# A one-core adaLN block with routed experts: own result buffers for the drain's blocks, block tables off the staging tile, and less row work on VectorE

## The edit

- `YS` and `Ids` get 16 buffers for the early blocks; the second eight of `YS` lie in the tile `QB`, which phase 2 no longer needs then. Early blocks no longer wait for `ysc`; late ones wait as before.
- The scratch of both tables moves from `Stage` to `Xh`. `early_table` waits for the last transposition of phase 1 in place of `w_lo`.
- The modulation rows of all batches are made once, in the prologue, on 8 partitions: a new matmul, an ACT copy, six VectorE instructions after the first norm. Per batch a matmul with a 0/1 matrix `PickB` spreads the rows over the partitions. `output` and `row_gates` go.
- `modulate` writes its sum straight into both copies in `HR` (one instruction of 1024 elements in place of one of 512) and writes the row numbers; VectorE's `rows` and `logits` go. It stays on POOL, but for the last batch.
- `counts` becomes one scan over 40 elements.
- ACT makes relu(-(gate)) and abs(gate) from PSUM, in place of the gate and its abs; VectorE's sum has two inputs and the running sum subtracts.
- In the drains, POOL's scatter of batch 7 goes ahead of the scatter of block 6; VectorE's slots of batch 7 and the late tables go one block earlier.

```diff
-        Ids = [sb(f"Ids{r}", [P, BH, 2], U32) for r in range(TURN)]
+        Ids = [sb(f"Ids{r}", [P, BH, 2], U32) for r in range(EB)]
-        SilB = sa("SilB", [P, P])
+        PickB = sa("PickB", [B, P])
+        RowsAll = Wmod[0:B, 0:4 * D].rearrange("b (j d) -> b j d", j=4)
-        Le = Stage[:].rearrange("p a n -> p (a n)")[:, 0:2 * LATE * E]...
+        Le = Xh[:].rearrange("p c d -> p (c d)")[:, 0:2 * LATE * E]...
+        YS += [QB[:].rearrange("p h t -> p (h t)").rearrange("p (r h d) -> p r h d", h=BH, d=D)[:, r] for r in range(EB - TURN)]
+        def slot_of(j, r):
+            return j if is_early(j) else r
+        def slot_free(eng, j, r, turn):
+            if not is_early(j):
+                wait(eng, f"ysc{r}", (turn - EB // TURN + 1) * (16 * BH))
...
         def modulate(eng, ops, b, u):
-            wait(eng, "rows_fin", b + 1)
+            wait(eng, "rows", b + 1)
             ops.tensor_tensor(H2[:], H2[:], Rows[u][:, 2:3, :].to_broadcast([P, C, D]), ALU.mult).then_inc(s["h2"], 1)
             wait(eng, "h2", 2 * b + 1)
-            ops.tensor_tensor(H2[:], H2[:], Rows[u][:, 1:2, :].to_broadcast([P, C, D]), ALU.add).then_inc(s["h2"], 1)
+            wait(eng, f"scat{u}", (b - u) * (16 * TOP * C // 2))
+            h2 = H2[:].rearrange("p (o c) d -> p o c d", o=1).to_broadcast([P, TOP, C, D])
+            shift = Rows[u][:, 1:2, :].rearrange("p (o c) d -> p o c d", o=1).to_broadcast([P, TOP, C, D])
+            ops.tensor_tensor(HR[u][:, :, :, 0:D], h2, shift, ALU.add).then_inc(s["h2"], 1)
+            ops.tensor_copy(HR[u][:, :, :, D:D + 1]....bitcast(I32), Place[:, b, :, :]).then_inc(s["row_id"], 1)
...
# POOL
-                     "p2_project:7 0-5 p3_scatter:6 p3_rows:7 6 p3_scatter:7 7-15", early,
+                     "p2_project:7 0-5 p3_scatter:6 p3_rows:7 p3_scatter:7 6-15", early,
# ACT
+            act.wait_ge(s["rows_all_ps"], 1)
+            nc.scalar.copy(Wmod[0:B, 0:4 * D], psO[0:B, :]).then_inc(s["rows_all"], 1)
-                nc.scalar.activation(GL[:], pjA[:], ACT.Identity, bias=Gb[:]).then_inc(s["gl_sb"], 1)
+                nc.scalar.activation(GL[:], pjA[:], ACT.Relu, bias=NegGb[:], scale=-1.0).then_inc(s["relu"], 1)
+                nc.scalar.activation(Ln1[:], pjA[:], ACT.Abs, bias=Gb[:]).then_inc(s["gl_sb"], 1)
-                nc.scalar.activation(Ln1[:], GL[:], ACT.Abs).then_inc(s["abs1"], 1)
# VectorE: norm1 of batch 0 is followed by all_rows
+            def all_rows():
+                dve.wait_ge(s["rows_all"], 1)
+                gates, sg, ab = RowsAll[:, 0:4:3, :], Sgn[:, 0:2, :], Sgn[:, 2:4, :]
...                                          # the five instructions of output and row_gates
+                dve.wait_ge(s["proj_in"], 96)
+                v.tensor_scalar(NegGb[:], Gb[:], -1.0, None, ALU.mult).then_inc(s["neg_b"], 1)
-            def rows(b, u):
-            def logits(b, u):
...
             def counts(b, u):
-                v.tensor_copy(Count[:, 0, :], Count[:, C, :]).then_inc(s["carry"], 1)
-                for c in range(C):
-                    v.tensor_tensor(Count[:, c + 1, :], Count[:, c, :], Sel[:, c, :], ALU.add).then_inc(s["count"], 1)
+                v.tensor_copy(Sel[:, :, 0:1], Count[:, :, C:]).then_inc(s["carry"], 1)
+                v.tensor_tensor_scan(flat(Count), flat(FromCarry), flat(Sel), 0.0, ALU.mult, ALU.add).then_inc(s["count"], 1)
...
             def early_table():
-                dve.wait_ge(s["w_lo"], E)
+                dve.wait_ge(s["xT1"], B)
...
-                "p1_stats+1 p2_mask0+0 p1_norm+1 p2_mask1+0 p2_state+0 p3_stats-1 p2_rows+0 p2_rowgates+0 "
-                "p3_norm-1 p2_mask2+0 p3_places-1 p2_mask3+0 p1_loggates+1 p1_sums+1 p3_rows-1 "
+                "p1_stats+1 p2_mask0+0 p1_norm+1 p2_mask1+0 p2_state+0 p3_stats-1 "
+                "p3_norm-1 p2_mask2+0 p2_mask3+0 p1_loggates+1 p1_sums+1 "
...
-                     "9 p3_slots:7 p3_softmax:7 10 table2 11 table3 12 table4 13-15", early,
+                     "p3_slots:7 p3_softmax:7 9 table2 10 table3 11 table4 12-15", early,
# PE
+            mm(psO[0:B, :], SilC[:], Wmod[:, 2 * D:6 * D], start=True, stop=True).then_inc(s["rows_all_ps"], 1)
-                mm(psT[:], SilB[:], Wmod[:, 2 * D:6 * D], start=True, stop=True).then_inc(s["rows_ps"], 1)
+                mm(psT[:], PickB[:], Wmod[0:B, 0:4 * D], start=True, stop=True).then_inc(s["rows_ps"], 1)
-                    ins = nc.tensor.transpose(psT[:, c * P:(c + 1) * P], H2[:, c, :], Id[:])
+                    ins = nc.tensor.transpose(psT[:, c * P:(c + 1) * P], HR[u][:, 0, c, 0:D], Id[:])
```

More of the change, by code:

```diff
@@ L470, in scatter @@
             def scatter(b, u):
-                wait(pool, "held", b + 7 if last(b) else b + 6 if isinstance(b, int) and b == EARLY else b)
+                wait(pool, "held", b + 6 if isinstance(b, int) and b >= EARLY else b)
                 wait(pool, "slotu", b + 1)
-                wait(pool, "row_h", TOP * b + TOP)
+                wait(pool, "h2", 2 * b + 2)
                 wait(pool, "row_id", b + 1)
@@ L639, in gb_rows @@
             def gb_rows(b, u):
-                wait(act, "rows_fin", b + 1)
+                wait(act, "rows", b + 1)
                 nc.scalar.copy(GBr[:, b, :], Rows[u][:, 3, :]).then_inc(s["gb_row"], 1)
@@ L678, in c @@
                 wait(act, "y_ps", j + 1)
-                wait(act, f"ysc{r}", turn * (16 * BH))
+                slot_free(act, j, r, turn)
                 wait(act, "ids", j + 1)
+                to = slot_of(j, r)
                 y = bank_y(j, r)[:, 0:BT].rearrange("p (h d) -> p h d", h=BH)
                 for half in range(BH):
-                    nc.scalar.activation(YS[r][:, half, :], y[:, half, :], ACT.Copy,
-                                         scale=Ids[r][:, half, 1:2].bitcast(F32)).then_inc(s["ys"], 1)
+                    nc.scalar.activation(YS[to][:, half, :], y[:, half, :], ACT.Copy,
+                                         scale=Ids[to][:, half, 1:2].bitcast(F32)).then_inc(s["ys"], 1)
             step, early_blocks = block_pipeline(a, b, c)
@@ L763, in norm1 @@
                 norm(b, 0, X[:, b, :, :], Xh, names1)
+                if isinstance(b, int) and b == 0:
+                    all_rows()
             def stats2(b, u):
@@ L882, in project @@
                 wait(dve, "x2", b)
-                wait(dve, "rows_used", b + 1)
+                wait(dve, "rows", b + 1)
                 v.tensor_tensor(At, psO[:].rearrange("p (c d) -> p c d", c=C), Rows[u][:, 0:1, :].to_broadcast([P, C, D]),
@@ L887, in project @@
                     add_attention(dve, v, b)
-            def rows(b, u):
-                wait(dve, f"scat{u}", (b - u) * (16 * TOP * C // 2))
-                v.tensor_copy(HR[u][:, :, :, D:D + 1].rearrange("p k c o -> p k (c o)").bitcast(I32), Place[:, b, :, :]).then_inc(s["row_id"], 1)
-            def logits(b, u):
-                wait(dve, "h2", 2 * b + 2)
-                for k in range(TOP):
-                    v.tensor_copy(HR[u][:, k, :, 0:D], H2[:]).then_inc(s["row_h"], 1)
             def logits_copy(b, u):
@@ L1058, in a @@
                 wait(dve, "xt_ps", j + 1)
-                wait(dve, f"ysc{r}", turn * (16 * BH))
-                v.tensor_copy(Ids[r][:], XR[r % RING][:, :, D:RW].bitcast(U32)).then_inc(s["ids"], 1)
+                slot_free(dve, j, r, turn)
+                v.tensor_copy(Ids[slot_of(j, r)][:], XR[r % RING][:, :, D:RW].bitcast(U32)).then_inc(s["ids"], 1)
                 wait(dve, "xt_hi", j + 1)
@@ L1090, in _ @@
                      p1_keysend=keys_end, p2_silu=scores, p2_mask0=part(masked, 0),
-                     p2_mask1=part(masked, 1), p2_state=state, p2_rows=output, p2_rowgates=row_gates,
+                     p2_mask1=part(masked, 1), p2_state=state,
                      p2_mask2=part(masked, 2), p2_mask3=part(masked, 3),
                      p2_squares=rms, p2_rms=rms_norm, p2_project=project, p3_stats=stats2, p3_norm=norm2,
-                     p3_places=rows, p3_rows=logits, p3_logits=logits_copy, p3_rank=rank, p3_counts=counts,
+                     p3_logits=logits_copy, p3_rank=rank, p3_counts=counts,
                      p3_softmax=softmax, p3_slots=slots)
```

83 lines of the change are left out of this document (42 added, 41 removed), and 6 rows, old and new, of the table min_val.

## The program it belongs to

```python
mod = (silu(c) @ wmod).reshape(8, 6, 1, 128)
sa, ca, ga, sb, cb, gb = (mod[:, i] for i in range(6))
ga = (2 * (ga >= 0) - 1) * maximum(abs(ga), 0.25)      # gb likewise
h = layernorm(x) * (1 + ca) + sa
# attention: q, k, v = h@Wq, h@Wk, h@Wv;  g = log_sigmoid(h@w1@w2 + gk_b) / 16
#   per head a state S = exp(g_t) S + k_t v_t^T, o_t = q_t S; rms norm, silu gate, Wo
x = x + ga * attention(h)
h = layernorm(x) * (1 + cb) + sb
# router: softmax over 8 logits, top 2; out = sum over the two of
#   weight * (gelu(h @ w1[e].T) @ w2[e].T)
x = x + gb * experts(h)
```

## The kernel as it stood

| | us |
|---|---|
| median of 3 runs (503.63 to 506.3) | 504.85 |
| the profiled execution: time | 506.09 |
| the profiled execution: span | 504.3 |
| busy in the span: PE | 384.7 |
| busy: VectorE (DVE) | 338.8 |
| busy: ScalarE (ACT) | 272.2 |
| busy: GpSimd (POOL) | 250.0 |

### One profiled run, no edit

How to read it: one execution, slowest core, us unless ns; L and a number is a source line. 1 busy time by engine, 2 the same in 40 slices (tenths; PEclk the granted TensorE clock), 3 DMA queues, 4 the chain that set the end, 5 groups by cost and what they waited for, 6 DMA issues and landing times.

```text
span 504.3 us, 8593 instructions
## 1 busy us (share of the span) xinstructions
PE 384.7 (76%) x2306; PEld 315.4 (63%) x2307; DVE 338.8 (67%) x871; ACT 272.2 (54%) x583; POOL 250.0 (50%) x271
## 2 busy tenths in 40 slices
PE   3839689598688688698698565799996999999500
PEld 1216376485465555475475455699996999999500
DVE  2345668798999998999999935766773334444067
ACT  2574675846845846736737710556663565565300
POOL 4021132446346357256266261235778888876642
PEclk9968879769798799779779775789999999999955
DMA  7600000001001001001001002011234322221085
GB/s 215 213 0 22 1 0 22 0 18 48 0 23 42 0 23 42 0 26 37 0 27 47 1 32 53 22 54 44 82 111 128 102 73 82 73 66 46 7 328 171
DMA packets 27633, 28.79 MB, mean 57 GB/s; under 512 B 4525, under 2 KB 22336, under 8 KB 27472
## 3 DMA queue, kind: packets, MB, share of 16 engines
q1 hardware_dynamic: 23056, 19.92, 13.2%
q0 software_dynamic: 4544, 8.47, 5.2%
HBM read 16.62 MB, written 12.67 MB: 58 GB/s over the span
## 4 chain that ended last, share of the span: by engine, by line
PE 51%; DVE 20%; issue 12%; ACT 10%; POOL 3%; DMA 2%; SPq 2%; DVEq 0%; ACTq 0%; POOLq 0%
PE ps L1292 11%; PE ps L1164 5%; PE ps L1180 4%; PE ps L1278 4%; PE ps L1280 3%; PE ps L1279 3%; PE ps L1149 3%; PE ps L1178 2%; PE ps L1131 2%; DVE KT L813 2%; ACT L585 2%; DVE Xh L910 2%; ACT L577 2%; PE ps L1128 2%; PE ps L1135 2%
## 5 line engine op out<-in xcount | busy, mean ns | idle before, releaser
L490 POOL DMA_INDIRECT expert_out<-YS,Ids x78 | 82.7, 1060 | 23.4 <-issue 21.2
L1292 PE MATMUL ps<-W,G 128*128 x624 | 77.1, 278 | 0.0
L480 POOL DMA_INDIRECT expert_rows<-HR,SlotI x64 | 64.6, 1009 | 20.8 <-issue 20.8
L1292 PEld LDWEIGHTS ps<-W,G 128*128 128x128 f32 x624 | 74.4, 195 | 0.0
L668 ACT ACTIVATE G<-ps 128x512 f32<-128x512 f32 x78 | 46.4, 599 | 9.1 <-PE ps L1280 4.0
L1278 PE MATMUL ps<-XThi,W1b 128*128 128x256 f32 x156 | 48.7, 312 | 2.4 <-DVE XTlo L1063 1.4
L1057 DVE CAST W1b<-W 128x1024 fp32r x39 | 27.7, 711 | 32.7 <-PE ps L1280 28.1
L684 ACT ACTIVATE YS<-ps,Ids 128x128 f32<-128x128 f32 x78 | 24.4, 365 | 45.4 <-PE ps L1292 44.2
L1280 PE MATMUL ps<-XThi,W1b 128*128 128x256 f32 x156 | 45.5, 292 | 0.0
L1279 PE MATMUL ps<-XTlo,W1b 128*128 128x256 f32 x156 | 45.4, 291 | 0.0
L1149 PE MATMUL ps<-Wvg,HT 128*128 128x512 f32 x64 | 36.0, 691 | 12.1 <-ACT Sg L583 12.1
(11 more groups left out here) (207 smaller groups left out, 873.3 us busy)
## 6 DMA issues: line engine op xcount, KB each, us to landing
XR<-expert_rows SPq DMA_DIRECT2D x39, 130.0 KB
Y<-expert_out SPq DMA_DIRECT2D x8, 512.0 KB, 7.0
Stage<-in_w1T SPq DMA_DIRECT2D x8, 256.0 KB, 2.8
W<-in_w2T SPq DMA_DIRECT2D x1, 2048.0 KB, 8.6
out<-X SPq DMA_DIRECT2D x8, 256.0 KB, 2.6
expert_out<-YS,Ids POOLq DMA_INDIRECT x78, 2.4
expert_rows<-PadRow SPq DMA_DIRECT2D x9, 130.0 KB, 2.9
expert_rows<-HR,SlotI POOLq DMA_INDIRECT x64, 2.3
```

The costliest lines, as they stand in the source:

```text
L480: nc.gpsimd.indirect_dma_start(rows_dram, bass.IndirectOffsetOnAxis(ap=SlotI[u][:, k, c:c + 1], axis=0), HR[u][:, k, c, :], None, bounds_c ...
L490: nc.gpsimd.indirect_dma_start(y_dram, bass.IndirectOffsetOnAxis(ap=Ids[r][:, half, 0:1], axis=0), YS[r][:, half, :], None, bounds_check=T ...
L1292: ins = mm(bank_y(j, r)[:, half * D:(half + 1) * D], G[r % 2][:, k, t], w2, start=(k == 0), stop=(k == KH - 1))
```

## Timing with the edit

The kernel now needs 3.2% less time.

The kernel after takes 489.5 us (median of 4 runs, 487.44 to 489.59), the kernel before on the same chip 505.58 (503.63 to 506.42): ratio 0.9677, 95% interval 0.9646 to 0.9707. Forecast were 490.3 us and a range of 480 to 498. So the two profiles, one execution each, overstate the gain by some 2.7 us. Medians and ratios are of runs within 1.5% of the kernel's fastest, which leaves out one run, of e4 (490.92 us).

The account below looks back on a forecast made before the run. Bound: a chain of waits per turn through ACT's table loads, VectorE, PE and a late mask, not VectorE's busy share. +1.2 - 4.0 - 10.3 - 1.5 = -14.6 from 506.09 gives 491.5, 490.3 us against the median; range 480 to 498.

Parts of the forecast that it names:

- prologue: Start of the kernel: new matmul and ACT copy delay the first batch, the gate's earlier Abs gives 0.6 back; +1.2 us.
- turns: Full turns: mask waits 2 x 0.9, part of 1.56, counts 2 x 0.5, a little late norm; -4.0 us.
- early table: Drain: the table no longer waits for the low part, so state and output matmuls come earlier; -10.3 us.
- hole, buffers: Between early and late blocks: slots and tables one block earlier bring PadAt forward; -1.5 us of a 4.2 us hole.
- The second bound: Drain: the prediction is wrong if the block pipeline starts later than 10 us after the state of batch 7.
- The first sign: Turns: the prediction is wrong if PE's transposition waits for POOL in most turns.
- VectorE's row numbers go: the masks' waits come off: Turns: without the 1.09 us instruction the mask comes earlier; PE's waits of 1.56 and twice some 0.9 us go.
- rival that POOL takes the mask's place: Turns: POOL's wider sum is last in every turn, so the turns gain nothing; 494.3 us, chance 0.25.
- counts: 0.5 where VectorE is last, in two turns of five: Turns: one scan for four additions saves 0.5 us between key product and state in two turns of five, else 0.
- the 1.56 us: Turn from 127.17: PE's whole mask wait, most of it lost again as the transposition and matmuls would not fit.
- the rival with VectorE as the bound: Turns: all work VectorE is rid of comes off, some 4.4 us per turn; 472 us, chance 0.11 (or half of it).
- the load of the first late block holds PE longest, eight serial padding writes; 1.5: Before the late blocks: PadAt to load takes 13.1 us; earlier slots and tables bring PadAt forward by 1.5 us.

Follow-up runs that it names:

- e4: The kernel after, with POOL's sum of 1024 elements in two of 512 and PE's transposition released by the first: 486.24 us, ratio 0.9593 to the kernel before.
- e1: The kernel before, with one edit alone: both tables on the tile of the normed rows, the early table waiting for a release long past: 495.63 us, ratio 0.9803.
- e2: The kernel after, with the tables back on the staging tile and the wait for the last low part restored: 499.69 us, ratio 0.9895 to the kernel before.
- e7: The kernel after, with 8 result buffers, the waits for landed results and POOL's old order again: 493.26 us, ratio 0.9763 to the kernel before.
- e8: The kernel after, with VectorE's slots, softmax and late tables one block later, as in the kernel before: 491.21 us, ratio 0.9726 to the kernel before.
- e6: The kernel before, with one more matmul of 512 columns in the prologue that nobody reads or waits for: 504.53 us, ratio 0.9986.
- e3: The kernel after, with the rows' second copy and the row numbers back on VectorE and POOL's sum narrow (512 elements): 490.6 us, ratio 0.9689 to the kernel before.
- e12: The kernel after, with the counts again as one copy and a chain of four additions in place of one scan: 493.56 us, ratio 0.9793 to the kernel before.
- e11: The kernel after, with VectorE doing the five instructions on modulation rows again in every turn, into unread scratch: 489.67 us, ratio 0.9688 to the kernel before.
- e5: The kernel after, with ACT's copy of all modulation rows moved behind the first batch's first Rstd: 486.59 us, ratio 0.9640 to the kernel before.
- e9: The kernel after with the edits of both e4 and e5: 483.91 us, ratio 0.9545 to the kernel before.

## Review

### Why the prediction came out right, step by step

The two profiles are cut where the values' matmuls of batch 1 start, which ends the prologue (57.22 before, 55.27 after), at the last full turn's end (276.03, 271.02), at the first block (321.95, 307.51) and at the end of the last block's matmuls (473.59, 454.74).

| step | forecast | in the two profiles | what the runs say |
|---|---|---|---|
| prologue | +1.2 | -1.95 | wrong; mostly luck of this pair |
| turns | -4.0 | -3.06 | size right, reasons not |
| early table | -10.3 | -9.4 | right: e1 -9.8, e2 +10.2 |
| hole, buffers | -1.5 | -4.4 | too small: e7 +3.8, e8 +1.7 |

The number came right because the largest term was right and the errors of the others, of 1 to 3 us each, were small beside the range. Of the 18.8 us between the two profiles, 2.7 are this pair's. Two of the prediction's own signs of being wrong were seen: PE's transposition waits for POOL in most turns, and the block pipeline starts 13.9 us after the state of batch 7 (291.95 to 305.89), where the bound was 10. The second bound was set too tight, as the kernel before has 12.4 there (307.87 to 320.28). The first sign names a step that did fail.

*Early table.* Each step was as foretold: no wait, the state at 291.95 instead of 307.87, then POOL's sum. Its lower end came nearly true because the scores ran at PE's lower rate.

*Turns.* Of the 3.06 us, 0.97 lie in the first of the six turns, up to the first mark of ACT that was used above, and no term had them. There the values' matmuls took 3.59 us before, with a granted clock of 0.56 in their first 2 us, and 1.98 after, at 1.00. This is not the chance of one profile: this stretch took 35.90 to 35.93 us in the three profiles with the old turns (before, e1, e6) and 34.93 to 34.96 in the eleven others. Why PE keeps its rate there stays open.

The five other turns gained 2.08 us, and the sum for them held two errors that cancel. The step "VectorE's row numbers go: the masks' waits come off" was paid for by POOL's wider sum: e3 and the kernel after have the same turns. The prediction let two of three turns find room beside ACT; the trace has PE waiting for POOL five times. The rival that POOL takes the mask's place was right for this step, and e4 shows what the step would have given. The step "counts: 0.5 where VectorE is last, in two turns of five" fits the kernel before, whose chain passes the counts in two turns. In the kernel after they stand ahead of the slots and of POOL's scatters, on the chain in four turns of five (e12), and are worth 2.85 in place of 1.0. That the turns would hang on this path was not foretold, and that the counts made up for the masks was luck. Nor is the sum tight: the terms that it names with a size give 2.8, and the other 1.2 were left to a part of the 1.56 us, of which the text says that most is lost, and to the late norm.

That the arithmetic on modulation rows costs nothing was right in the kernel after (e11), so the rival with VectorE as the bound falls. The other edits together gave the five turns nothing; this is the sum of the runs, and the new form of the gates was not run by itself.

*Hole.* The step that failed is "the load of the first late block holds PE longest, eight serial padding writes; 1.5". From PadAt (355.48) to the load (368.18) are still 12.7 us, where 13.1 were read. But PadAt came 48.0 us after the first block in place of 50.5, where the prediction took off 1.5; with the late tables (e8) it is 50.3 and PE waits 4.49 us. The scatter of batch 7, of which the prediction says that it ends well before the pads land, landed 0.6 us ahead of them, and with the old buffers and POOL's old order (e7) it came last: PadAt is at 49.1 there and PE waits 2.61. So the change needed POOL's side, buffers and order together, as much as the earlier tables. And the price of the rate lost in a long stall, some 1.5 us, stood in no term. Of the 4.4 us, 3.2 are the stall and 1.6 the late blocks; the early blocks got 0.4 longer.

*Prologue.* ACT's Rstd did come later, by 2.2 us where 1.9 were forecast, and e5 takes most of that back. But in none of the eight profiles with this prologue does the prologue end later by what was forecast: the values of batch 1 start between 2.2 us earlier and 0.2 later than in the profile of before. The three early ones have PE's higher rate early (the gate's matrix takes 1.12 to 1.30 us there, 2.07 in the other five). What made up for ACT's delay in the five is not shown.

### What to carry to other kernels

Before work is moved from one engine to another, ask whether the new engine's instruction ends on the chain too: split it so that its first reader is released by the first half. Such a move can also make another path the chain: here it ran over POOL's scatters, with the counts of 0.8 us ahead of them in four turns of five, and past 1.8 us of row arithmetic. Where a load needs two things that end 0.2 us apart, both have to come earlier. And a stall of PE is to be priced with the matmuls behind it that run at the lower rate.

### What was unexpected of the hardware

*VectorE's scan and POOL's products exclude each other.* In the rows above the scan starts at 155.69 inside POOL's sum (155.27 to 157.86) and ends at 158.94, 1.1 us behind it; POOL's copy starts behind the sum and ends with the scan. In e4, with halves, the scan takes 2.17 us on the mean and POOL's second half 2.11 in place of 1.27; in e3, where the scan meets no POOL product, 1.23. The Trainium skill, "SBUF — State Buffer", section "Who interferes with whom", says that a VectorE instruction with two SBUF inputs and a GpSimd instruction that reads SBUF block each other for a whole instruction, and that issue order decides who waits; the scan, which has two, behaves so here in both directions. The row that the prediction set beside this rule, L892, is a copy with one input and so no case of it; the scan is.

*The moment of PE's higher rate.* Two kernels with the same prologue, e5 and e9, have it at different places; first e5, then e9:

```profile
15.29 1.34 PE L1149 MATMUL ps<-Ln,W2k 16*128 16x512 f32 x2
```

```profile
14.73 2.07 PE L1149 MATMUL ps<-Ln,W2k 16*128 16x512 f32 x2
```

In the early blocks it is the same: 62.07 us with a granted clock of 0.93 in their first 22.5 us (the kernel after), 64.59 with 0.76 in as long a piece (e11, whose blocks are the same code). So a part of what two profiles differ by, up to some 2.5 us in such a stretch, need not come from the edit; the ratios of several runs decide.
